# Slice weights scaled and split on GpSimd, attention masks moved ahead on VectorE, three filler products ahead of the mixing

**Profiler page.** One profiled execution on the slowest core, in us unless ns is written; L12 is line 12 of the kernel. 1 busy time (PEld: TensorE's weight loads), 2 busy tenths in 40 slices (PEclk: granted clock), 3 DMA queues, 4 the chain that ended last, 5 costly groups with the idle time before them and its releaser, 6 DMA issues.

```text
span 160.6 us, 5770 instructions
## 1 busy us (share of the span) xinstructions
PE 144.8 (90%) x2366; PEld 116.3 (72%) x2366; DVE 110.5 (69%) x306; ACT 87.2 (54%) x205; POOL 68.5 (43%) x146
## 2 busy tenths in 40 slices
PE   7799999989998868999999999999978789999981
PEld 7488878888467555876878788878867558777741
DVE  4423588887872895997988857765487876677651
ACT  3251844207459685787686775572256335554621
POOL 6876029226574639494672861120000003333420
PEclk9999999959999999999999999999999999999999
DMA  3921021999200000000000000000000000000001
GB/s 116 300 69 42 15 52 26 201 205 219 42 0 0 4 4 0 4 4 0 4 4 4 6 4 0 4 6 4 0 4 0 0 0 2 4 0 0 0 4 35
DMA packets 10221, 5.58 MB, mean 35 GB/s; under 512 B 5138, under 2 KB 9234, under 8 KB 10196
## 3 DMA queue, kind: packets, MB, share of 16 engines
q1 hardware_dynamic: 10144, 5.21, 14.3%
q10 hardware_dynamic: 52, 0.01, 0.0%
HBM read 5.08 MB, written 0.14 MB: 32 GB/s over the span
## 4 chain that ended last, share of the span: by engine, by line
PE 59%; DVE 21%; ACT 11%; issue 4%; DMA 2%; POOL 1%; DVEq 0%; ACTq 0%; POOLq 0%
PE bank L1304 51%; PE bank L1311 5%; DVE umax L1131 3%; PE bank L1308 2%; DMA region<-in_x_dram 2%; DVE smax L1075 2%; ACT etx L396 2%; ACT L405 2%; DVE usum L1144 2%; ACT region L565 1%; DVE stats L974 1%; ACT fe L589 1%; DVE sexp L1081 1%; DVE region L1227 1%; DVE ssum L1086 1%
## 5 line engine op out<-in xcount | busy, mean ns | idle before, releaser
L859 POOL TENSOR_TENSOR total<-total,fe 128x272 f32<-128x272 f32 x12 | 9.3, 771 | 39.0 <-DVE fe L1280 39.0
L675 ACT ACTIVATE region<-bank 128x272 f32<-128x272 f32 x32 | 12.4, 403 | 10.6 <-PE bank L1304 10.6
L1227 DVE TENSOR_TENSOR region<-region,bank 128x272 f32<-128x272 f32 x32 | 13.5, 437 | 4.1 <-ACT region L675 2.5
L830 POOL TENSOR_TENSOR etx<-etx,urec 128x272 f32<-128x272 f32 x16 | 10.4, 653 | 10.5 <-DVE urec L1146 10.5
L565 ACT ACTIVATE region<-bank,imgmask 128x512 f32<-128x512 f32 (+1 forms) x17 | 11.4, 684 | 3.7 <-PE bank L1304 3.7
L1144 DVE TENSOR_REDUCE usum<-fe 128x8 f32<-128x512 f32 x16 | 10.8, 676 | 3.6 <-ACT fe L589 3.1
L1131 DVE TENSOR_REDUCE umax<-bank 128x8 fp32r<-128x512 f32 x16 | 10.7, 666 | 3.3 <-PE bank L1304 3.1
L1304 PEld LDWEIGHTS bank<-sn,region 64*64 64x64 f32 x512 | 9.6, 134 | 4.2 <-issue 2.6
L1304 PE MATMUL bank<-sn,region 64*64 64x64 f32 x512 | 11.7, 224 | 0.5 <-ACT fe L589 0.3
L396 ACT ACTIVATE region<-bank 128x272 f32<-128x272 f32 (+1 forms) x19 | 8.3, 434 | 6.6 <-PE bank L1311 4.3
L820 POOL TENSOR_TENSOR sw<-sexp,srec 128x512 f32<-128x512 f32 x6 | 6.3, 1044 | 11.6 <-DVE srec L1088 11.6
(11 more groups left out here) (280 smaller groups left out, 382.5 us busy)
## 6 DMA issues: line engine op xcount, KB each, us to landing
w<-in_L_ffn_w_dram SPq DMA_DIRECT2D x5, 512.0 KB, 9.0
region<-in_x_dram SPq DMA_DIRECT2D x6, 256.0 KB, 4.3
region<-in_L_tok_W_dram SPq DMA_DIRECT2D x1, 192.0 KB, 3.4
wfx_a<-in_L_ffn_W_fx_dram SPq DMA_DIRECT2D x1, 128.0 KB
wx_a<-in_L_ffn_W_x_dram SPq DMA_DIRECT2D x1, 128.0 KB
wout<-in_L_ffn_W_out_dram SPq DMA_DIRECT2D x1, 128.0 KB, 2.3
out_dram<-xn SPq DMA_DIRECT2D x2, 64.0 KB, 1.7
wv<-in_L_ffn_W_v_dram SPq DMA_DIRECT2D x2, 16.0 KB
```

What stands on the lines that cost most here:

```text
L675: nc.scalar.activation(silu[:, n % SILUS, :], bank[2 * n % RING][:, 0:HALF], ACT.Silu).then_inc(s["e_silu"], 1)
L830: nc.gpsimd.tensor_tensor(mine, mine, urec[:, t % 2, p, :].unsqueeze(2).unsqueeze(3).to_broadcast([128, H, 2, N]), ALU.mult).then_inc(s["u ...
L859: nc.gpsimd.tensor_tensor(mine, mine, share[:, d % SHARES, :], ALU.add).then_inc(s["e_acc"], 1)
L1227: nc.vector.tensor_tensor(hid[:, n % HIDS, :], silu[:, n % SILUS, :], bank[(2 * n + 1) % RING][:, 0:HALF], ALU.mult).then_inc(s["e_hid"], 1)
```

**Timings so far.**

| what | value |
|---|---|
| median of three runs | 162.32 us (162.19 to 165.32) |
| the profiled execution | 162.37 us, span 160.6 us |
| TensorE busy | 144.8 us, 90% of the span |
| VectorE busy | 110.5 us, 69% |
| ScalarE busy | 87.2 us, 54% |
| GpSimd busy | 68.5 us, 43% |
| chain that ended last | TensorE 59%, VectorE 21%, ScalarE 11% of the span |
| mean granted TensorE clock | 0.989 of full speed |

**Computes.**

```python
# first attention (keys softmaxed over the tokens, batch-normalised, applied to the queries)
lam = einsum('bnd,bne->bde', softmax(key, axis=1), value)
bn  = (lam - mean) * rsqrt(var + eps) * gamma + beta
h   = h + einsum('bnd,bde->bne', query, bn)
# slice attention: each head projects the normalised tokens on 64 slices
temp = clip(temperature, 0.1, 5.0)
slice_weights = softmax(((layernorm(h) @ W_x_h + b_x_h) @ W_slice + b_slice) / temp, over the slices)
```

**Modification.** VectorE's clip and reciprocal of the temperature move ahead of the batch-norm statistics. VectorE keeps the addition of the slice bias, and the two masks follow it directly. Scaling `ws`, the copy to `wsh` and the subtraction to `wsl` move to GpSimd, ahead of its addition of the output bias. On TensorE three fillers into bank 2 stand between the offset's products and the mixing.

```diff
@@ GpSimd
             nc.gpsimd.memset(xn[:, :, D - 1:D], 1.0).then_inc(s["x_one"], 1)
+            pool.wait_ge(s["rt"], 2)
+            pool.wait_ge(s["ws_sb"], 1)
+            nc.gpsimd.tensor_tensor(ws[:, :, :], ws[:, :, :], rtemp[:, :].unsqueeze(2).to_broadcast([128, H, S]), ALU.mult).then_inc(s["ws_sb"], 1)
+            pool.wait_ge(s["ws_sb"], 2)
+            nc.gpsimd.tensor_copy(wsh[:, :, :], ws[:, :, :]).then_inc(s["ws_sb"], 1)
+            pool.wait_ge(s["ws_sb"], 3)
+            nc.gpsimd.tensor_tensor(wsl[:, :, :], ws[:, :, :], wsh[:, :, :].bitcast(F32), ALU.subtract).then_inc(s["ws_sb"], 1)
             pool.wait_ge(s["h_upd"], 2)
@@ VectorE
+            dve.wait_ge(s["f0_in"], 5 * 16)
+            nc.vector.tensor_scalar(rtemp[:, :], temp[:, :], 0.1, 5.0, ALU.max, ALU.min).then_inc(s["rt"], 1)
+            dve.wait_ge(s["rt"], 1)
+            nc.vector.reciprocal(rtemp[:, :], rtemp[:, :]).then_inc(s["rt"], 1)
             for t in range(NT):
                 dve.wait_ge(s["lam_ps"], t + 1)
...
-            dve.wait_ge(s["f0_in"], 5 * 16)
-            nc.vector.tensor_scalar(rtemp[:, :], temp[:, :], 0.1, 5.0, ALU.max, ALU.min).then_inc(s["rt"], 1)
-            dve.wait_ge(s["rt"], 1)
-            nc.vector.reciprocal(rtemp[:, :], rtemp[:, :]).then_inc(s["rt"], 1)
-            dve.wait_ge(s["rt"], 2)
             dve.wait_ge(s["ws_ps"], 2)
...
                                     bslice[:, :].unsqueeze(1).unsqueeze(1).to_broadcast([128, 2, HH, S]), ALU.add).then_inc(s["ws_sb"], 1)
-            dve.wait_ge(s["ws_sb"], 1)
-            nc.vector.tensor_tensor(ws[:, :, :], ws[:, :, :], rtemp[:, :].unsqueeze(2).to_broadcast([128, H, S]), ALU.mult).then_inc(s["ws_sb"], 1)
             mask_attention()
-
-            dve.wait_ge(s["ws_sb"], 2)
-            cp(wsh[:, :, :], ws[:, :, :]).then_inc(s["ws_sb"], 1)
-            dve.wait_ge(s["ws_sb"], 3)
-            nc.vector.tensor_tensor(wsl[:, :, :], ws[:, :, :], wsh[:, :, :].bitcast(F32), ALU.subtract).then_inc(s["ws_sb"], 1)
@@ TensorE
             pe.wait_ge(s["ao_bias"], 1)
+            keep_clock(2, 3)
             for t in range(NT):
                 pe.wait_ge(s["at_sb"], t // 3 + 1)
                 last = mixed(t, v0, False, t == NT - 1)
```

**Effect.** Change in run time: +2.4%.

The changed kernel took 166.37 us (median of four executions, 165.13 to 166.83) against 162.31 us for the kernel before: a ratio of 1.0241, 95% interval 1.0167 to 1.0315. Measured a second time on another occasion, it took 163.26 us beside 163.75 us, a ratio of 1.0014 (0.9969 to 1.0059). The ratios leave out executions more than 1.5% above the fastest of the same kernel (one of four of the kernel before on the first occasion, 15 of 31 on the second), but all four of the changed kernel count in the first ratio, although its fastest execution on the second occasion took 162.72 us.

A forecast was written before the change was run, and what follows sets the result against it. Bound by one chain: scaled queries, attention products, VectorE's masks, TensorE's mixing, the update of h, the layernorm. The sum was 162.32 - 0.5 = 161.8 us, with 160.9 to 162.9 holding 8 times in 10.

The forecast's parts named there:

- the range: Whole kernel: 160.9 to 162.9 us, expected to hold 8 times in 10, around the forecast of 161.8 us.
- The temperature's 0.35 us fit into VectorE's wait for the statistics.: On VectorE, ahead of the statistics: the moved temperature work, 0.35 us, should fit into its wait there.
- The masks end before the offset's products.: On VectorE, ahead of the mixing: the masks should end near 31.8 us, before the offset's products, done at 31.97 before.
- The gain is the gap that is filled: TensorE, ahead of the mixing: three fillers keep the clock at 1.00, and all behind the mixing comes 0.5 us earlier.
- the way to slower that the prediction had named: TensorE, at the mixing: clock falls despite the fillers, h comes 0.7 us later, 163.0 us; no chance of its own.
- At full clock the mixing ends 0.6 us sooner.: On TensorE: if the clock stays at 1.00, the mixing ends near 33.6 us instead of 34.16.
- GpSimd's three operations cost nothing.: On GpSimd: about 1.04 us each, from 31.2 to about 34.5, ahead of the updated h, costing nothing.
- The layernorm's fillers end earlier and the clock may fall in the gap behind them.: TensorE, ahead of the transposes: eight fillers end earlier, leaving a longer gap where the clock may fall; no size given.

**Why the prediction was wrong.**

The prediction was 161.8 us (160.9 to 162.9), 0.5 us faster, within 2% of before.

**The main cause of the measured 2.4% is not the change.** The profiled execution of the changed kernel is 2.7 us longer than that of the kernel before, and 1.46 us of that are lost ahead of the first changed instruction, where TensorE's clock fell from 2.4 to 1.2 GHz near 7.65 us. The kernel before, with the fillers alone added, lost the same 1.46 us at the start in its trace, and in another trace of this study the same start took 3.43 us longer. Measured again, the changed kernel stood at 1.0014 of the kernel before (0.9969 to 1.0059), and a trace with the same start as before had a span of 160.9 us against 160.6. That all four first executions came out long is chance as far as the runs show: on the second occasion seven of ten took 162.72 to 164.15 us. What the three longer ones of the four lost (spans of 164.2 to 165.0 us) was not traced; by my estimate, a start 3.43 us longer would bring the 160.9 us to 164.3. So the first step that failed is the range: the prediction set it by the median alone and put the start at nothing, though the times before spread from 162.19 to 165.32. The Trainium skill, "TensorE: Matmul & The Clock Gate", section "What's actually happening", says that the number of slow matmuls at a kernel's start changes from run to run; the traces agree, with 0.66 us in one execution and 1.12 us in two others for the same four transposes near 10 us.

**What the change itself does is nothing or a little worse, instead of 0.5 us better: the temperature it moves costs 1.04 us of the path, and the filled gap gives only 0.34 us back where the clock holds.** With the same start as before, `h` was updated 0.70 us later.

- *The temperature's 0.35 us fit into VectorE's wait for the statistics.* This step failed. The clip of 128x8 numbers took 1.72 us instead of 0.15, until GpSimd's clearing of `etx` (2.16 us) was over, and the statistics started 1.04 us late. With the clearing moved ahead, the same clip at the same place took 0.21 us and the statistics were on time. The offset's products still ended 0.24 us later than before, behind an idle of VectorE ahead of the scaled queries, which all traces with the temperature moved have and no run here explains. The prediction looked at VectorE's free time and not at what GpSimd did in it, though the 2.13 us of clearing at 25.13 stood in the trace. The Trainium skill, "SBUF — State Buffer", section "Who interferes with whom", states that VectorE's copies, casts and `tensor_scalar` can contend with GpSimd, and that whichever starts second then waits for the whole of the other's instruction; the trace agrees, the clip starting 0.47 us into the clearing and ending within 0.03 us of it.
- *The masks end before the offset's products.* Right: in the changed kernel they end at 34.10, the products at 34.46. The reading that the second mask had released the mixing before was wrong, at no cost to the sum: the mixing started at 32.60, the second mask ended at 32.68, and the kernel's first mixing products wait for the first mask alone.
- *The gain is the gap that is filled: three fillers, some 0.65 us of issue, keep the clock, and 0.5 us are gained.* The mechanism came in one trace, smaller, and failed in another. Where the clock held, the fillers took 0.86 us from their start to that of the mixing, and `h` followed the offset's products by 1.88 us instead of 2.22: 0.34 us gained. Where the clock fell all the same, it followed by 2.85 us: 0.63 us lost, the way to slower that the prediction had named (0.7 us). And with the masks early there is hardly a gap left to fill: in the trace of the changed kernel without fillers the mixing started 0.05 us after the offset's products, at full clock (0.85 us), and `h` came 0.89 us earlier than with them. The times do not show that saving (1.0035 of the kernel before without fillers, 0.9991 to 1.0078), and the clock without them averaged 0.967 to 0.995, where six of ten executions with them averaged 1.00; so whether the fillers pay in the changed kernel stays open. Fillers added alone to the kernel before, with its late masks, held the clock in the mixing and brought `h` 0.34 us forward, as the prediction had it.
- *At full clock the mixing ends 0.6 us sooner.* The size was right: 21 products in 0.85 us instead of 1.40.
- *GpSimd's three operations cost nothing.* Right for this change: 1.04, 0.61 and 1.27 us, done long before they are read. Once `h` came earlier they were no longer free: the output bias, pushed back behind them, ran beside the layernorm's subtraction, which took 0.78 and 0.79 us in the two traces where they overlapped, instead of 0.56.
- *The layernorm's fillers end earlier and the clock may fall in the gap behind them.* It did not in the changed kernel's trace at full clock: TensorE sat idle for 1.02 us ahead of the transposes, and the granted clock stayed at 1.00.

That the clip's stall and the fillers together are what the change lost is borne out by taking both out: with `etx` cleared early and no fillers, the rest of the change stood at 0.9954 of the kernel before (0.9916 to 0.9993), and `h` came 0.96 us earlier in its trace.

What stays open is when the clock falls. With the change as it is, the fillers ran at full clock in one trace and lost it in another; with `etx` cleared early they lost it; in the four other traces (no fillers, temperature alone moved, both costs out, fillers alone) the mixing kept it. Without fillers most executions still average a clock below 0.99, so it fell in them too, at places that the two traces without fillers do not settle. No run here separates the reason.

**What to carry to other kernels.**

Before a small operation is put into an engine's idle time, read what the other engines do in those same microseconds: a clip of 0.15 us became 1.72 us beside a clearing on GpSimd. Fillers are cheap where the engine would wait anyway; if the same change removes the wait, they go onto the path (0.89 us here, in the traces), and have to be weighed anew against the clock that they hold. Where the first microseconds of a kernel differ between executions, count from a point behind them, and believe no ratio of a few executions that is smaller than that difference.

**What the runs showed of the hardware.**

- The start of TensorE is a matter of the execution: the same products lead to the first layernorm's output at 17.69 us at the earliest and at 21.12 us at the latest in eight traces. In the slowest, the granted clock in the rows reads 1.00 while the products have their 1.2 GHz lengths until about 13.5 us.
- The same VectorE subtraction with two inputs in SBUF took 0.78 and 0.79 us in the two traces where it overlapped a GpSimd addition that reads SBUF, and 0.56 us without the overlap.
- With the temperature alone moved, 1.0 us of VectorE stall came into the path ahead of the statistics and the kernel was no longer for it (ratio 0.9968, 0.9920 to 1.0016); in its trace the clock stayed at 1.00 in the mixing, where it had fallen before.
